# Landmark attention: later batches' landmarks inside the score loop, and the first token scores between other products

### What does this kernel compute?

```python
H, m, (B, N, D) = 16, 64, (4, 512, 128)
x = x + 0.5 * _L0_ffn_ref(_layernorm(x), ...)
# attention, hd = 8
q, k, v = split(_layernorm(x) @ w_qkv); q = q / sqrt(hd)
k_lm = k.reshape(B, H, m, N // m, hd).mean(axis=-2)      # landmarks
q_lm = q.reshape(B, H, m, N // m, hd).mean(axis=-2)
kernel1 = softmax(q @ k_lm.T)       # tokens x landmarks
kernel2 = softmax(q_lm @ k_lm.T)    # landmarks x landmarks
kernel3 = softmax(q_lm @ k.T)       # landmarks x tokens
x = x + (kernel1 @ iterative_inv(kernel2) @ (kernel3 @ v)) @ w_proj
x = x + 0.5 * _L0_ffn_ref(_layernorm(x), ...)
...
```

### What was edited?

The last of the 32 additions of expert output to x in the first mixture of experts goes from POOL to DVE. Two waits for the last update at the head of ScalarE's and VectorE's part of the attention are gone; only the normalisation waits. The landmarks of batches 2 and 3 are formed in eight pieces in rounds 1 to 8 of the score loop, each after the round's other DVE work; the head-mask product is cut in two halves of 128x512, for all batches. The first three score products of the token loop (tile 0, both halves, and tile 1, first half) are issued in and just behind the last inversion step, as are their softmax parts on DVE; the products `W` of batches 1 to 3 stand in rounds 1 to 3 of the token loop, each batch in its own bank, and the wait for all four is replaced by one for each in the first tile.

```diff
-            POOL_ADDS = 12 if srt else STEPS
+            POOL_ADDS = 12 if srt else STEPS - 1
...
+                else:
+                    add(DVE, STEPS - 1)
...
+            bankW = bank[3], bank[5], bank[6], bank[7]
...
             def scalar_engine():
-                SCL.wait_ge(*updated[-1])
                 SCL.wait_ge(*smalls)
...
             def vector_engine():
-                DVE.wait_ge(*updated[-1])
...
+                def sums(b, src, lm, ready):
+                    DVE.wait_ge(*ready(b + 1))
+                    return DVE.tensor_reduce(out=lm[:, b, :], in_=src[:, b * S:(b + 1) * S].rearrange("p (m r) -> p m r", r=R),
+                                             axis=AX, op=ALU.add)
+                def q_landmarks(b):
+                    sums(b, qT, qlm, q_ready)
+                def k_landmarks(b):
+                    sums(b, kT, klm, k_ready).then_inc(*lm_sum.inc)
                     DVE.wait_ge(*lm_sum(b + 1))
                     for lm in (qlm, klm):
                         last = DVE.tensor_scalar(lm[:, b, :], lm[:, b, :], 1.0 / R, None, ALU.mult)
                     last.then_inc(*lm_ready.inc)
+                def by_heads(b, half):
                     DVE.wait_ge(*lm_ready(b + 1))
+                    last = DVE.tensor_tensor(QB[:, b, half * H * M // 2:(half + 1) * H * M // 2]..., ALU.mult)
+                    if half:
+                        last.then_inc(*QB_ready.inc)

                 norm.statistics(NG - 1, updated[NG - 1])
                 evict_k(0)
+                evict_k(1)
                 norm.normalise(NG - 1)
-                evict_k(1)
-                for b in range(B):
-                    landmarks(b)
-                    if b + 2 < B:
-                        evict_k(b + 2)
+                q_landmarks(0)
+                k_landmarks(0)
+                by_heads(0, 0)
+                by_heads(0, 1)
+                evict_k(2)
+                q_landmarks(1)
+                k_landmarks(1)
+                evict_k(3)
+                by_heads(1, 0)
+                by_heads(1, 1)
...
+                    if n in (1, 5):
+                        q_landmarks(2 + n // 5)
+                    if n in (2, 6):
+                        k_landmarks(2 + n // 6)
+                    if n in (3, 4):
+                        by_heads(2, n - 3)
+                    if n in (7, 8):
+                        by_heads(3, n - 7)
...
+                        if n == 5 and b in (1, 2):
+                            softmax1(0, b - 1)
...
+                evict_w(0)
+                softmax1(1, 0)
...
-                for n in range(NT + 4):
+                for n in range(1, NT + 4):
                     if n < NT:
-                        softmax1(n)
+                        if n > 1:
+                            softmax1(n, 0)
+                        softmax1(n, 1)
+                    if n < B:
+                        evict_w(n)
...
                     for b in range(B):
+                        if n == 5 and b > 1:
+                            scores1(0, b - 2)
                         PE.wait_ge(*Q_ready[b](n + 1))
                         times(b, Q[b], slice(M if n == 5 else 0, TC), QQ_mm[b])
-                for b in range(B):
-                    PE.wait_ge(*next_ready[b](6))
...
-                PE.wait_ge(*W_ready(B))
-                PE.wait_ge(*KB_ready(B))
...
+                landmark_values(0)
+                scores1(1, 0)
...
-                for n in range(NT + 4):
+                for n in range(1, NT + 4):
                     if n < NT:
-                        scores1(n)
+                        if n > 1:
+                            scores1(n, 0)
+                        scores1(n, 1)
+                    if n < B:
+                        landmark_values(n)
```

More of the change, by code:

```diff
@@ L1543, in landmarks @@
                     last.then_inc(*lm_ready.inc)
+                def by_heads(b, half):
                     DVE.wait_ge(*lm_ready(b + 1))
-                    DVE.tensor_tensor(QB[:, b, :].rearrange("p (h m) -> p h m", m=M),
-                                      qlm[:, b, :].unsqueeze(1).broadcast_to([P, H, M]), hm, ALU.mult).then_inc(*QB_ready.inc)
+                    last = DVE.tensor_tensor(QB[:, b, half * H * M // 2:(half + 1) * H * M // 2].rearrange("p (h m) -> p h m", m=M),
+                                             qlm[:, b, :].unsqueeze(1).broadcast_to([P, H // 2, M]),
+                                             hm[:, half * H // 2:(half + 1) * H // 2, :], ALU.mult)
+                    if half:
+                        last.then_inc(*QB_ready.inc)
                 norm.statistics(NG - 1, updated[NG - 1])
                 evict_k(0)
+                evict_k(1)
                 norm.normalise(NG - 1)
-                evict_k(1)
-                for b in range(B):
-                    landmarks(b)
-                    if b + 2 < B:
-                        evict_k(b + 2)
+                q_landmarks(0)
[8 more added lines that the diff above has]
+                by_heads(1, 1)
                 DVE.wait_ge(*attn0_const(1))
@@ L1616, in combine, with softmax1 @@
                     return DVE.scalar_tensor_tensor(out=out, in0=in0, scalar=scalar, in1=in1, op0=ALU.mult, op1=op1)
+                def softmax1(t, h):
+                    i = 2 * t + h
+                    DVE.wait_ge(*s1_mm(i + 1))
+                    if t > 1:
+                        DVE.wait_ge(*t1_mm(2 * t - 2))
+                    DV(DVE.tensor_reduce(out=m1[h][:, :], in_=pv(bank[i % 3]), axis=AX, op=ALU.max))
+                    DVE.tensor_tensor(E1[t % 2][:, h * 512:(h + 1) * 512].rearrange("p (k m) -> p k m", m=M),
+                                      pv(bank[i % 3]), m8(m1[h][:, :]), ALU.subtract).then_inc(*e1_in.inc)
                 for n in range(6):
@@ L1633, in vector_engine, with evict_w @@
                         DVE.wait_ge(*next_ready[b](n + 1))
-                for b in range(B):
+                        if n == 5 and b in (1, 2):
+                            softmax1(0, b - 1)
+                def evict_w(b):
                     DVE.wait_ge(*W_mm(b + 1))
@@ L1638, in vector_engine @@
                         last = DVE.scalar_tensor_tensor(
-                            out=WB[r, b, :, HD * h:HD * h + HD], in0=bank[2 * b][r, 0:NK * HD].rearrange("p (k d) -> p k d", d=HD),
+                            out=WB[r, b, :, HD * h:HD * h + HD], in0=bankW[b][r, 0:NK * HD].rearrange("p (k d) -> p k d", d=HD),
                             scalar=0.25 ** 6, in1=rden[r, b, :].unsqueeze(2).broadcast_to([64, NK, HD]), op0=ALU.mult, op1=ALU.mult)
                     last.then_inc(*W_ready.inc)
[L1643 to L1651, removed]
+                evict_w(0)
+                softmax1(1, 0)
                 def divide1(t):
@@ L1782, in times, with scores1 @@
                     last.then_inc(*done.inc)
+                def scores1(t, h):
+                    i = 2 * t + h
+                    if i < 3:
+                        PE.wait_ge(*next_ready[i // 2](6))
+                        PE.wait_ge(*KB_ready(1))
+                    else:
+                        PE.wait_ge(*e1_in(i - 2))
+                    if t % TB == 0 and h == 0:
+                        PE.wait_ge(*KB_ready(t // TB + 1))
+                    PE.matmul(bank[i % 3][:, :], qT[:, t * P:(t + 1) * P], KB[:, t // TB, h * 512:(h + 1) * 512],
+                              start=True, stop=True).then_inc(*s1_mm.inc)
                 for n in range(6):
@@ L1791, in tensor_engine, with landmark_values @@
                     for b in range(B):
+                        if n == 5 and b > 1:
+                            scores1(0, b - 2)
                         PE.wait_ge(*Q_ready[b](n + 1))
                         times(b, Q[b], slice(M if n == 5 else 0, TC), QQ_mm[b])
-                for b in range(B):
-                    PE.wait_ge(*next_ready[b](6))
+                def landmark_values(b):
+                    PE.wait_ge(*next_ready[min(b + 1, B - 1)](6))
                     for k in range(NK):
                         for r in HALF:
-                            last = PE.matmul(bank[2 * b][r, k * HD:(k + 1) * HD], K[b][r, k, :], A[b][r, k, M:TC], start=True, stop=True)
+                            last = PE.matmul(bankW[b][r, k * HD:(k + 1) * HD], K[b][r, k, :], A[b][r, k, M:TC], start=True, stop=True)
                     last.then_inc(*W_mm.inc)
-                PE.wait_ge(*W_ready(B))
-                PE.wait_ge(*KB_ready(B))
[L1803 to L1810, removed]
+                landmark_values(0)
+                scores1(1, 0)
                 def transpose1(t):
                     PE.wait_ge(*e1_ready(2 * t + 2))
+                    if t == 0:
+                        PE.wait_ge(*W_ready(1))
                     for h in range(2):
@@ L1825, in values1 @@
                         PE.wait_ge(*sv_ready(t))
+                    else:
+                        PE.wait_ge(*W_ready(2))
```

(9 more changed lines are left out.)

### What did one profiled run look like?

How to read it: one execution, slowest core, us unless ns; L and a number is a source line. 1 busy time by engine, 2 the same in 40 slices (tenths; PEclk the granted TensorE clock), 3 DMA queues, 4 the chain that set the end, 5 groups by cost and what they waited for, 6 DMA issues and landing times.

```text
span 920.4 us, 18707 instructions
## 1 busy us (share of the span) xinstructions
PE 751.7 (82%) x6380; PEld 614.3 (67%) x6380; DVE 549.0 (60%) x1659; ACT 429.9 (47%) x1105; POOL 494.0 (54%) x488
## 2 busy tenths in 40 slices
PE   7889978889999998878999779936978997789800
PEld 6778745579967776767777768823656775678700
DVE  5984575668677758878774344412877663344405
ACT  3657646656145545555522456630454323466600
POOL 4745540016282024656673677776347773677773
PEclk9999979999899989999999999977998999999955
DMA  9999999900050040001112444415001113344216
GB/s 232 212 217 218 218 216 211 215 10 4 6 167 15 1 142 19 2 32 38 45 57 76 134 117 124 115 52 190 20 26 54 54 58 102 96 124 123 86 51 234
DMA packets 125756, 94.65 MB, mean 103 GB/s; under 512 B 10624, under 2 KB 116480, under 8 KB 125664
## 3 DMA queue, kind: packets, MB, share of 16 engines
q1 hardware_dynamic: 113472, 71.19, 33.7%
q0 software_dynamic: 10176, 21.65, 6.8%
q10 hardware_dynamic: 2016, 0.63, 0.3%
HBM read 34.05 MB, written 59.38 MB: 102 GB/s over the span
## 4 chain that ended last, share of the span: by engine, by line
PE 41%; POOL 20%; DVE 18%; issue 11%; ACT 6%; DMA 3%; SPq 0%; ACTq 0%; POOLq 0%; DVEq 0%
POOL sorted_rows L446 11%; POOL expert_rows L708 7%; PE banks L1780 5%; PE banks L1252 4%; PE banks L1827 3%; PE banks L856 3%; PE banks L1809 3%; PE banks L864 2%; PE banks L858 2%; DVE h L819 2%; PE banks L857 2%; ACT sg L746 2%; PE banks L397 2%; PE banks L398 2%; PE banks L172 2%
## 5 line engine op out<-in xcount | busy, mean ns | idle before, releaser
L708 POOL DMA_INDIRECT expert_rows<-y,goal x190 | 182.0, 958 | 90.2 <-issue 53.1
L446 POOL DMA_INDIRECT sorted_rows<-rows_x,row_of x128 | 126.7, 990 | 68.1 <-issue 37.2
L1126 ACT ACTIVATE ys<-banks,wtab 128x128 f32<-128x128 f32 x256 | 73.3, 371 | 62.7 <-PE banks L1252 52.0
L819 DVE TENSOR_TENSOR h<-sg,banks 128x512 f32<-128x512 f32 (+1 forms) x50 | 33.3, 666 | 95.5 <-ACT sg L746 94.4
L397 PE MATMUL banks<-x_high,w_high 128*128 128x512 f32 x192 | 85.5, 445 | 0.5 <-POOL w_low L1005 0.5
L1052 POOL TENSOR_TENSOR x<-ys,x 128x512 f32<-128x512 f32 x44 | 56.4, 1281 | 52.7 <-ACT ys L1126 52.2
L1252 PE MATMUL banks<-w,hT 128*128 128x128 f32 x512 | 73.6, 289 | 12.0 <-DVE hT L1167 11.4
L1252 PEld LDWEIGHTS banks<-w,hT 128*128 128x128 f32 x512 | 67.0, 199 | 21.6 <-DVE hT L1167 19.3
L399 PE MATMUL banks<-x_high,w_low 128*128 128x512 f32 x192 | 77.1, 402 | 0.0
L398 PE MATMUL banks<-x_low,w_high 128*128 128x512 f32 x192 | 76.9, 401 | 0.0
L856 PE MATMUL banks<-routed_high,t_high 128*128 x192 | 59.6, 310 | 20.7 <-DVE t_low L800 11.4
(11 more groups left out here) (305 smaller groups left out, 1880.3 us busy)
## 6 DMA issues: line engine op xcount, KB each, us to landing
sorted_rows<-zeros SPq DMA_DIRECT2D x32, 1120.0 KB, 17.0
tile<-sorted_rows SPq DMA_DIRECT2D x192, 70.0 KB, 2.0
routed_low<-in_ffn_w SPq DMA_DIRECT2D x8, 512.0 KB, 3.8
w<-in_ffn_w SPq DMA_DIRECT2D x20, 192.0 KB, 5.2
expert_rows<-y,goal POOLq DMA_INDIRECT x190
routed_down<-in_ffn_w SPq DMA_DIRECT2D x8, 256.0 KB, 5.3
sorted_rows<-rows_x,row_of POOLq DMA_INDIRECT x128
xnT<-expert_rows SPq DMA_DIRECT2D x2, 1024.0 KB, 5.7
```

Of the source, the lines that this page charges most:

```text
L446: POOL.indirect_dma_start(sorted_rows, bass.IndirectOffsetOnAxis(self.row_of[:, g, i:i + 1], 0), rows_x[:, 4 * g + i % 4, :], None).then_i ...
L708: POOL.indirect_dma_start(expert_rows, bass.IndirectOffsetOnAxis(goal[:, 4 * q + i:4 * q + i + 1], 0), y[q % 6][:, i * P:(i + 1) * P], Non ...
L1126: last = SCL.mul(ys[s % 2][:, j * P:(j + 1) * P], bank[4 + s % 2][:, j * P:(j + 1) * P], wtab[:, t, e:e + 1])
```

### What were the times without the change?

| what | value |
|---|---|
| time, median of 3 runs | 919.43 us (918.59 to 921.22) |
| profiled execution: its own time | 921.65 us |
| profiled execution: span | 920.4 us |
| busy in the span: PE, DVE, POOL, ACT | 751.7, 549.0, 494.0, 429.9 us |
| chain that ended last: PE, POOL, DVE | 41%, 20%, 18% |
| last update of x before the attention, POOL (L1052) | 105.85 to 107.13 us |
| PE, DVE busy in 135 to 160 us (score loop) | 22.36, 14.24 of 25 us |
| PE, DVE busy in 264 to 320 us (token loop) | 56.00, 40.83 of 56 us |
| chain, one round of the token loop: L1809, L1818, L1827 | 1.72, 0.87, 1.70 us |

### Did it help?

| | before | after |
|---|---|---|
| median of 28 runs | 920.26 us | 925.7 us |
| lowest to highest | 917.64 to 923.35 | 917.17 to 934.18 |
| profiled execution: span | 920.4 us | 919.7 us |
| PE, DVE busy in it | 751.7, 549.0 us | 756.4, 553.0 us |

A forecast was written before the change was run, and what follows sets the result against it. The prediction took PE to be held up by DVE's program order at two seams of the attention. Its terms, 4.5 + 3 - 1.5 + 2.5 + 0.6 = 9.1 us gained, gave 910.3 us, between 905.5 and 915.0.

The forecast's parts named there:

- The first maximum near 118 us, PE's work 4 to 5 us earlier: Head of the score loop: DVE's first maximum starts near 118 instead of 124.24 us, PE's transposes earlier; counted as 4.5 us gained.
- The low clock goes away, 3 us come back: Head of the score loop: PE kept at work avoids the low clock; at most 4.6 us back, 3 counted.
- The rival that was named: Score loop: low clock lasts some 20 us, moved pieces fully on the chain; ends near 926 us; slower had chance 0.03.
- The moved pieces cost 1.5 us: Score loop: eight landmark pieces of about 0.7 us mostly fit into DVE's idle time; 1.5 us charged.
- The second seam gives 2.5 us: First W product to scores of tile 3: 3.4 of 17.3 us is waiting and slowed scores; interleaving returns about 2.5 us.
- The last addition on DVE gives 0.6 us: First mixture of experts: moving the last addition of expert output from POOL to DVE gains about 0.6 us.

### Why was the prediction wrong?

The forecast was 910.3 us, 9 us faster, with 0.93 for faster. Measured was 925.7 against 920.3 us, 0.4% slower (ratio 1.0042, 1.0024 to 1.0059).

**The main cause.** The low clock at the head of the score loop did not go away, and the moved pieces took back the little that was won; on top of that, in part of the executions the clock stays low for much longer. The first half is shown. In the profiled execution the clock was low from 119.8 to 133.5 us, PE reached the first transposes of the loop only 1.7 us earlier (124.10 against 125.80), its waits for the copies of `yT` in the loop rose from 3.6 to 6.0 us, and the transposes behind the loop began at 196.63 instead of 196.34 us. The new part costs this at an equal clock too: from the first scores to the transposes behind the loop pass 78.6 us in three traces with the new landmark part and 77.0 in two with the old one, all five with the clock low for 13.6 or 13.7 us at the same place. (The kernel before itself, with 10.2 us at low clock, took 77.9.)

The second half, the tail of longer times that lifts the median, is in part argued. Across the 30 recorded executions of the changed kernel the time follows the mean granted clock: 920.0 us on average at 0.930 or more, level with before, and 929.4 at 0.919 or less. In two of five traces with the new landmark part, on two other chips and one of them with its head-mask products whole, the clock was low for 41 and 44 us in the loop, which ended at 205 and 207 us; in three traces with the old part it was low for 10.2 to 13.7 us, and the loop ended at 195 to 196. That the long times on the chip of the result come about this way is likely, but no execution that took so long was traced there, and two traces in five against none in three is little. Nor does the mean clock say all: on a further chip, at 0.923 or less, the kernel before took 922.5 to 924.9 us (12 executions, with the stores that clear a buffer as they were or moved to a later place), the changed kernel with these stores moved 926.1 to 929.1 (four).

The head of the loop could be changed. Three extra matmuls on PE, at two places where it waits ahead of the loop, leave DVE's order and the pieces as they are; with them the low clock in the loop lasts 3.4 us in each of three traces, not 13.6 and more, and the loop ends 3 us or more earlier (193.5, 193.5 and 192.6 us). With the clearing stores kept out of the inversion, the kernel before took 921.2 us (mean clock 0.9279), the changed kernel 924.8 (0.9261), and the changed kernel with the extra matmuls 920.4 (0.9309). The times with and without them overlap widely (913.7 to 928.7 and 914.2 to 929.1), so the 4.4 us between the medians is a rough size. On another chip, with the stores in place, they brought nothing: 924.7 us with them and 923.5 without, at 0.9289 and 0.9303. And they were never put into the kernel before, whose clock was low for 13.7 us at the same place in a trace of its own: they may help it as much, so they don't prove that the change brought the low clock.

The Trainium skill, "TensorE: Matmul & The Clock Gate", Part 1, says that the throttled clock is the default and that activity releases it. The traces agree in so far as the extra matmuls went with a low stretch of 3.4 us instead of 13.6 or more. Its section "Why this matters for your kernels" names idle gaps of PE as what loses the clock again. The traces show more than that: the largest wait for another engine just before the clock fell was 1.42 us, PE was then busy 15.0 of 15 us, and the clock was low all the same. Part 4 adds that transposes don't count as busy in the same way. This loop is full of them and of small matmuls, which would fit; no run here separates the two.

Point by point:

- *The first maximum near 118 us, PE's work 4 to 5 us earlier.* Half right. It came at 120.5 instead of 124.2 us, but the first transposes came 1.7 us earlier, and by the scores of the fourth round (i = 6 and 7) PE's lead was 1.8 us (133.68 against 135.49). The sum had left out two things. PE crossed its work before the transposes at the lower clock, where the kernel2 product and the next scores took 2.0 us more than before (3.06 and 2.08 instead of 2.00 and 1.13). And the cut into halves lets POOL's product in between: the pair takes 3.00 and 2.68 us instead of 1.23. With whole products the maximum came 1.7 us earlier, at 118.8 us, but the time did not show it. The Trainium skill, "SBUF — State Buffer", "Who interferes with whom", says that a DVE instruction with two SBUF inputs contends with a GpSimd instruction that reads SBUF, and that the shared ports are an exclusive lock. Both orders in the traces agree: with whole products POOL's takes 2.87 us when it starts behind DVE's and 1.90 when it starts first, and DVE's takes 1.23 and 2.32.
- *The low clock goes away, 3 us come back.* This is the step that failed. It rested on the thought that PE at work keeps its clock. PE was busy for 15.0 of the 15 us from 119 to 134 and the clock stood at 0.54: low for 13.7 us instead of 10.2. The rival that was named, the low clock lasting some 20 us with the pieces fully on the chain, was priced at 926 us, and slower had a chance of only 0.03. The median of 925.7 lies near its price, but not by its sum: the traces show 13.7 us of low clock in the loop, or 41 and 44.
- *The moved pieces cost 1.5 us.* Undersized: PE's waits for the copies of `yT` rose from 3.6 to 6.0 us, by 2.4. That is more than the lead of 1.7 to 1.8 us.
- *The second seam gives 2.5 us* (the first token scores in the last inversion step, the products `W` between token scores). In size about right where it was alone: the kernel with only that part changed had a ratio of 0.9965 (0.9936 to 0.9993), about 3 us. The sum behind it had `W` as 5.3 us at full clock; 5.28 us was partly at the lower clock, at full clock it is about 4.2 (an estimate: 32 of its 128 matmuls take 1.08 to 1.10 us in the later traces), so 4.5 and not 3.4 us was waiting and slowed work. It depends on the clock too. From the start of the inversion to the last output product pass 134.5 us in the kernel before, with 6.8 us of low clock at the seam, and 135.4 with its stores moved, with 10.2 us; in the changed kernel 135.7 with 10.2 us, and 131.4 with the stores moved, where the seam had none. At the same 10.2 us the traces show no gain, so what the seam wins may be that the clock falls there less often.
- *The last addition on DVE gives 0.6 us.* Right: the statistics start at 106.69 instead of 107.25 us.

On another chip the changed kernel was faster than before (923.5 against 927.3 us, ratio 0.9967, 0.9947 to 0.9987), with a mean clock of 0.930. On a third, with the stores moved in both, it stood at 924.8 against 921.2 us (ratio to the kernel before 1.001, 0.9984 to 1.0036, so not clear of noise). So the sign of this change was not the same on every chip. By the account above it is a matter of how often the clock stays low; why that differs between chips is open. The chip where the change was faster is one where the stores still ran in the inversion and PE stood there for 1.52 us; whether the kernel before loses more there is also open, since it was not traced on it.

### What carries over to other kernels?

Take a gain in front of a stretch of small matmuls and transposes as real only if the granted clock there is known from traces; look at several executions, since one profile may show the clock at its best. When the time of a kernel spreads more after a change, sort the executions by mean clock, and compare only traces with the same low stretches: that is how the 1.6 us that the new part adds to the loop came apart from the clock here. Try a remedy on the kernel before as well, or it doesn't tell what the change did. And before cutting a DVE instruction with two inputs in SBUF into pieces, look at what POOL does at that moment: each cut is a place where POOL can get in first.

### What did the runs show of the hardware?

- The granted clock fell with PE busy most of the time: in one trace at 160 us, after a round in which PE's longest wait was 1.38 us, and it stayed at half for 17 us of work without a gap (18.0 of 18 us busy, mean 0.53). The same wait of 1.38 us stands in other traces with no fall behind it. Three matmuls of 128x384 (two of them took 1.46 us), put where PE waited anyway, went with a low stretch at the head of the loop of 3.4 us in three traces of three, where without them it began with 10.2 to 13.7 us.
- While stores to device memory ran (DMA share about 1.0), PE stood for 1.5 to 4.0 us with nothing that it waits for, in a part with some 34 matmuls per us. An inversion that started 4.4 us earlier stood 2.5 us longer (4.01 against 1.52). The Trainium skill, "Runtime: NRT & Kernel Launch", "Instruction fetch mechanics", says that an engine's sequencer fetches its instructions by a DMA queue of its own, mostly hidden; a late fetch would fit, but no run shows it. Nor is it shown that moving the stores takes these waits away: they were moved only on a chip where they would have ended at about its start anyway.
- The same 36 MB of stores ran at some 210 GB/s on one chip and at about 190 on two others, and the kernel before took 920 us on the first and 927 and 929 on those. On a fourth, at some 203 GB/s, it took 921.
